# Second copies of high queries, high keys and positions: made by GpSimd inside SBUF in place of loads

## What was changed

For the heads after the first, four kinds of load go: the high half of the biased-for-position queries and that of the content queries into `qh` (2 pieces), the high keys into the upper half (1 piece), and both parts of the positions into the upper half (2 pieces, only where a new head's positions begin, every second of the 8). GpSimd makes them with copies of 64 partitions x 512 float16 from the other half of the partitions: 24 copies a head, 40 where positions are new, two in each of the tiles 6 to 25 of the head before. The remaining 10 pieces are loaded every 7 steps from step 8 on. TensorE waits for the count of these copies instead of for the loads that go.

```diff
--- before.py
+++ after.py
@@ -1966,6 +1966,7 @@
     RING = 12
     AHEAD = 6
     POS = 12
+    DUPS = 8
     W = seq + P
     LEAD = POS // QT
     VW = 2 * HD + 1
@@ -1997,7 +1998,7 @@
         const_in, zeros_made = m.sem("const_in"), m.sem("zeros_made")
         qc_in = [m.sem(f"qc_in{p}") for p in range(2)]
         qv_in = [m.sem(f"qv_in{p}") for p in range(2)]
-        qh_in = [m.sem(f"qh_in{p}") for p in range(2)]
+        repeated = m.sem("repeated")
         k_in = [m.sem(f"k_in{p}") for p in range(2)]
         v_in = [m.sem(f"v_in{p}") for p in range(2)]
         p_in = [m.sem(f"p_in{p}") for p in range(2)]
@@ -2016,6 +2017,19 @@
 
             return g // batches, g % batches
 
+        def keys_in(g):
+
+            return 48 * (g // 2 + 1) + (16 if g % 2 == 0 else 0)
+
+        def repeats(g, pieces):
+
+            skip = [2 * DUPS if e % batches else 0 for e in range(g + 1)]
+            return sum(5 * DUPS - skip[e] for e in range(1, g)) + max(pieces - skip[g], 0)
+
+        def places_in(h):
+
+            return 32 * (h // 2 + 1) + (32 if h % 2 == 0 else 0)
+
         def bank_of(n, i):
 
             return (2 * n + i) % 3
@@ -2066,23 +2080,19 @@
 
             def load_piece(g, i):
 
-                if i < 4:
+                if i < 2:
                     if g % batches == 0:
-                        load_place(g, i // 2, i % 2)
+                        load_place(g, 0, i)
+                elif i < 4:
+                    load_query(g, i - 2, 1, qv_sb, 3 - i, qv_in)
                 elif i < 6:
-                    load_query(g, i - 4, 1, qv_sb, 5 - i, qv_in)
+                    load_query(g, i - 4, 0, qc_sb, i - 4, qc_in)
                 elif i == 6:
-                    load_query(g, 0, 1, qh_sb, 0, qh_in)
+                    load_key(g, 0)
                 elif i == 7:
-                    load_query(g, 0, 0, qh_sb, 1, qh_in)
+                    load_key_low(g)
                 elif i < 10:
-                    load_query(g, i - 8, 0, qc_sb, i - 8, qc_in)
-                elif i < 12:
-                    load_key(g, i - 10)
-                elif i == 12:
-                    load_key_low(g)
-                else:
-                    load_value(g, i - 13)
+                    load_value(g, i - 8)
 
             def write_g(n):
                 t, c = n // QT, n % QT
@@ -2108,8 +2118,9 @@
                 for a in range(2):
                     sp.dma_start(p_sb[a * HD:(a + 1) * HD, 0, part, 2 + ahead.done:2 + seq],
                                  p_tab[part, 0, 0:HD, ahead.done:seq]).then_inc(p_in[0], 16)
-            for i in range(8, 15):
+            for i in range(4, 10):
                 load_piece(0, i)
+            load_key(0, 1)
             for n in range(N + 3):
                 last = n % QT == QT - 1
                 if n >= 3 and last:
@@ -2120,7 +2131,7 @@
                     read_pos(n - 3)
                 slot = n - POS
                 g, at = slot // per_head + 1, slot % per_head
-                if slot >= 0 and at % 7 == 1 and at // 7 < 16 and at > 7 and g < heads:
+                if slot >= 0 and at % 7 == 1 and at // 7 < 11 and at > 7 and g < heads:
                     if at // 7 == 1:
                         sp.wait_ge(weighed, per_head * (g - 1))
                     load_piece(g, at // 7 - 1)
@@ -2138,8 +2149,9 @@
                         pe.wait_ge(ahead.p_in, 64)
                     else:
                         pe.wait_ge(qv_in[g % 2], 32 * (g // 2 + g % 2))
-                        pe.wait_ge(qh_in[g % 2], 32 * (g // 2 + g % 2))
-                    pe.wait_ge(p_in[h % 2], 64 * (h // 2 + 1))
+                        pe.wait_ge(repeated, repeats(g, 4 * DUPS))
+                    if h == 0:
+                        pe.wait_ge(p_in[0], 64)
                 if n >= 1 and not low_rows:
                     pe.wait_ge(g_copied, n)
                 here, after = slice(i * P, (i + 1) * P), slice(i * P + 1, (i + 1) * P + 1)
@@ -2183,7 +2195,9 @@
                 g, i = t // tiles, t % tiles
                 if i == 0 and c == 0:
                     pe.wait_ge(qc_in[g % 2], 32 * (g // 2 + 1))
-                    pe.wait_ge(k_in[g % 2], 64 * (g // 2 + 1))
+                    pe.wait_ge(k_in[g % 2], keys_in(g))
+                    if g:
+                        pe.wait_ge(repeated, repeats(g, 5 * DUPS))
                 if n >= 1:
                     pe.wait_ge(added, n)
                 for half in range(2):
@@ -2351,12 +2365,43 @@
                     pool.wait_ge(g_out[QT - 1], 16 * j)
                 nc.gpsimd.tensor_copy(g_sb[:, seq:W], o_all[:, (j + LEAD) % 2, VW:VW + P]).then_inc(tail_made, 1)
 
+            def repeat(g, i):
+
+                h, _ = head_of(g)
+                part, chunk = divmod(i, DUPS)
+                lower, upper = slice(0, HD), slice(HD, 2 * HD)
+                cols = slice(chunk * (seq // DUPS), (chunk + 1) * (seq // DUPS))
+                if part < 2 and g % batches:
+                    return
+                pool.wait_ge(tail_made, min((g - 1) * tiles + i // 2 + 7 + LEAD, n_tiles))
+                if repeats(g, i):
+                    pool.wait_ge(repeated, repeats(g, i))
+                if part < 2:
+                    pool.wait_ge(p_in[h % 2], places_in(h))
+                    shifted = slice(cols.start + 2, cols.stop + 2)
+                    nc.gpsimd.tensor_copy(p_sb[upper, h % 2, part, shifted], p_sb[lower, h % 2, part, shifted]).then_inc(repeated, 1)
+                elif part == 2:
+                    pool.wait_ge(qv_in[g % 2], 32 * (g // 2 + g % 2))
+                    nc.gpsimd.tensor_copy(qh_sb[lower, g % 2, cols], qv_sb[upper, g % 2, cols]).then_inc(repeated, 1)
+                elif part == 3:
+                    pool.wait_ge(qc_in[g % 2], 32 * (g // 2 + 1))
+                    nc.gpsimd.tensor_copy(qh_sb[upper, g % 2, cols], qc_sb[lower, g % 2, cols]).then_inc(repeated, 1)
+                else:
+                    pool.wait_ge(k_in[g % 2], keys_in(g))
+                    nc.gpsimd.tensor_copy(k_sb[upper, g % 2, cols], k_sb[lower, g % 2, cols]).then_inc(repeated, 1)
+
             for j in range(LEAD):
                 tail(j)
             for t in range(n_tiles):
                 h, b = head_of(t // tiles)
                 if t + LEAD < n_tiles:
                     tail(t + LEAD)
+                g, step = t // tiles + 1, t % tiles - 6
+                if g < heads and 0 <= step < 5 * DUPS // 2:
+                    repeat(g, 2 * step)
+                    repeat(g, 2 * step + 1)
+                    if repeats(g, 2 * step + 2):
+                        pool.wait_ge(repeated, repeats(g, 2 * step + 2))
                 pool.wait_ge(ctx_made, t + 1)
                 pool.dma_start(ctx_out(b, h, t % tiles), o_out[:, t % 2, :]).then_inc(stored[t % 2], 16)
             for p in range(2):
```

## The program it belongs to

```python
content_score = jnp.einsum('bshd,bthd->bhst', q + u_bias, k)
pos_score = jnp.einsum('bshd,thd->bhst', q + v_bias, p)
pos_score = rel_shift(pos_score)
score = (content_score + pos_score) / np.sqrt(D).astype(np.float32)
attn = jax.nn.softmax(score, axis=-1)
ctx = jnp.einsum('bhst,bthd->bshd', attn, v).reshape(B, S, D)
```

## Baseline

| what | value |
|---|---|
| time, median of 3 runs | 4861.64 us (4843.07 to 4865.16) |
| the profiled execution: its time, its span | 4855.66 us, 4853.8 us |
| TensorE busy | 4387.0 us, 90% |
| VectorE busy | 3879.0 us, 80% |
| ScalarE busy | 3818.5 us, 79% |
| GpSimd busy | 737.7 us, 15% |
| attention of layer 1 in the trace | about 1062 to 4314 us |
| DMA in 1800 to 2400 us | busy share 0.99, 356 GB/s |

### Profiler output for the unedited kernel

The page is one execution under the profiler, slowest core; times in us unless marked ns, Lnnn a source line. Parts: engine busy times, 40 slices in busy tenths (PEclk is TensorE's granted clock), DMA queues, the critical chain, the costliest instruction groups (busy, mean ns, idle before and its releaser), DMA issues. The chain is left out here.

```text
span 4853.8 us, 128518 instructions
## 1 busy us (share of the span) xinstructions
PE 4387.0 (90%) x50568; PEld 2864.8 (59%) x50568; DVE 3879.0 (80%) x7472; ACT 3818.5 (79%) x4807; POOL 737.7 (15%) x996
## 2 busy tenths in 40 slices
PE   7889797869999999999999999999999999979996
PEld 4467565535556556656655665655565566656674
DVE  7689754858888888888888888888888888867676
ACT  3377553649999989999999999999999999964542
POOL 3255432530000000000000000000000000012120
PEclk9999999989999999999999999999999999989998
DMA  6787433789999999999999999999999999961112
GB/s 186 208 197 181 110 104 98 252 268 346 359 366 356 348 352 365 352 347 364 353 363 365 358 355 354 363 356 360 365 350 356 358 359 349 351 212 45 42 35 69
DMA packets 521375, 1368.60 MB, mean 282 GB/s; under 512 B 54080, under 2 KB 238528, under 8 KB 515968
## 3 DMA queue, kind: packets, MB, share of 16 engines
q1 hardware_dynamic: 494016, 1320.13, 77.4%
q0 software_dynamic: 18112, 32.56, 2.6%
q10 hardware_dynamic: 8704, 8.39, 0.9%
HBM read 707.53 MB, written 653.33 MB: 280 GB/s over the span
## 5 line engine op out<-in xcount | busy, mean ns | idle before, releaser
L2270 DVE TENSOR_TENSOR f_lo<-f_t_ps,f_hi 128x512 f16<-128x512 f32 x2048 | 1318.4, 686 | 330.0 <-ACT f_hi L2325 320.8
L2316 ACT ACTIVATE f_g<-f_g_ps 128x1024 f32<-128x1024 f32 x1024 | 1049.8, 1025 | 242.5 <-PE f_g_ps L2162 224.5
L2332 ACT ACTIVATE f_s<-f_s,f_neg_max 128x1024 f32<-128x1024 f32 x1024 | 1178.5, 1151 | 13.1 <-DVE f_neg_max L2262 12.6
L2325 ACT ACTIVATE f_hi<-f_t_ps 128x1024 f16<-128x1024 f32 x1024 | 1043.7, 1019 | 9.7 <-PE f_t_ps L2211 9.7
L2255 DVE CUSTOM_DVE_ANT_0 f_s<-f_s_ps,f_s,f_run_max 128x1024 f32<-128x1024 f32 x768 | 980.6, 1277 | 85.4 <-issue 74.4
L2211 PEld LDWEIGHTS f_t_ps<-f_id,f_s 64*128 64x128 f32 x16384 | 669.0, 139 | 247.9 <-issue 174.1
L2191 PE MATMUL f_s_ps<-f_k,f_qc 128*128 128x512 f16 x2048 | 622.5, 386 | 181.1 <-DVE f_run_max L2255 156.1
L2211 PE MATMUL f_t_ps<-f_id,f_s 64*128 64x64 f32 x16384 | 708.8, 225 | 9.4 <-DVE f_lo L2270 5.0
L2223 PE MATMUL f_o_ps<-f_v,f_hi 128*128 128x129 f16 x8192 | 664.4, 223 | 0.0
L2155 PE MATMUL f_g_ps<-first_p,first_qv 128*128 128x512 f16 (+1 forms) x2240 | 620.1, 366 | 27.8 <-DMA first_p<-p_tab 19.8
L2223 PEld LDWEIGHTS f_o_ps<-f_v,f_hi 128*128 128x128 f16 x8192 | 482.5, 98 | 69.4
(11 more groups left out here) (231 smaller groups left out, 5962.7 us busy)
## 6 DMA issues: line engine op xcount, KB each, us to landing
f_s<-g_tab SPq DMA_DIRECT2D x1024, 512.0 KB, 6.1
g_tab<-f_g SPq DMA_DIRECT2D x768, 512.0 KB, 5.3
g_tab<-f_g SPq DMA_DIRECT2D x256, 576.0 KB, 5.8
qk_t<-qkv_qk_o SPq DMA_DIRECT2D x32, 512.0 KB
q_tab<-tab_qo SPq DMA_DIRECT2D x16, 1024.0 KB, 5.1
win_q<-qk_t POOLq DMA_DIRECT2D x60, 256.0 KB, 7.8
win_v<-v_strips SPq DMA_DIRECT2D x64, 224.0 KB
v_strips<-qkv_v_o SPq DMA_DIRECT2D x128, 88.0 KB
```

The lines of the kernel that those rows point to most:

```text
L2270: nc.vector.tensor_tensor(by_half(lo_sb[:, n % 2])[:, half], t_ps[:, bank], by_half(hi_sb[:, n % 2])[:, half], ALU.subtract).then_inc(lo_h ...
L2316: nc.scalar.activation(g_sb[:, c * CH:(c + 1) * CH], g_ps[:], ACT.Copy).then_inc(g_copied, 1)
L2325: nc.scalar.activation(by_half(hi_sb[:, n % 2]), t_ps[:, first:second + 1:second - first], ACT.Copy).then_inc(hi_made, 1)
L2332: nc.scalar.activation(s_sb[:, n % RING], s_sb[:, n % RING], ACT.Exp, bias=neg_max[:, t % 2:t % 2 + 1], scale=sc).then_inc(exped, 1)
```

## Timing with the edit

Change in run time: -0.68%.

With the copies in place of the loads the kernel took 4825.14 us (median of 7 runs, 4813.82 to 4831.20), the kernel before 4861.64 us (median of 7, 4843.07 to 4865.19). The ratio is 0.9932, with a 95% interval of 0.9915 to 0.9949, so the change saved about 33 us, 0.7%.

The account below looks back on a forecast made before the run. It took ScalarE and TensorE (about 95% busy) and the DMA engines (97 to 99%) as nearly full, with loads lengthening steps. 4861.6 - 28, a little less for moved waits, gave 4835 us, range 4812 to 4866 us (8 in 10).

Parts of the forecast that it names:

- the loads are a price of the steps: In layer 1's attention, steps last 3.18 us with input loads and 3.05 us without; all loads together cost 93 us.
- a load is priced by its size: Attention input loads cost 1.04 us for each 512 KB, so removing 27 such loads gives 28 us.
- a second reading: 13 of 14 high-query loads were followed by VectorE add waits, 18.1 us; this reading makes the gain 38 us.
- a copy takes at most 1.2 us: Each of 216 added GpSimd copies takes at most about 1.2 us; GpSimd is idle for most of a 12 us tile.
- GpSimd doesn't slow VectorE: VectorE's add stays at 1273 to 1286 ns beside tail copies, so no slowing is expected; 0 to 8 us allowed.
- The way to the other side: GpSimd copies and VectorE hinder each other at SBUF, half of 259 us lost: 4964 us; slower by over 0.5% 0.09.

## Afterwards

### Why the prediction was right, and where it was not

The main cause of the measured 33 us: in the attention the 16 DMA engines are busy at 0.96 to 1.00 in nearly every stretch read, writing the position scores to HBM and reading them back. VectorE is ready to add such scores a median of 7.9 us after SyncE has issued their read. An input load of 512 KB on 64 partitions goes through the same engines, and the reads issued within 8 us behind it took a median of 8.3 us to land in the kernel before, the others 5.8; so VectorE's add waits for some of them, by up to 2.2 us. The change takes 27 of these loads away. The add's waits fell from 74.7 to 49.0 us and the attention became 30.0 us shorter. With the 27 loads put back whole and the copies kept, three tiles later, the kernel took 4856.59 us against 4858.45 before, ratio 1.0005: nothing of the gain was left. With the same loads cut to a sixteenth of their bytes and the copies in the same later place it took 4825.08 us, the whole gain.

- **That the loads are a price of the steps, though TensorE and ScalarE are nearly full.** Right. The prediction read it from steps of 3.18 us among loads and 3.05 us without, and put the 27 loads at 28 us and the whole at 4835 us. Measured were 33 us by the ratio and 4825.14 us, on the side to which it gave 0.54, faster by over 0.5%. Per removed load that is 33 / 27 = 1.2 us in place of 1.04. That it came so near is in part luck: one instruction more or less among the 118 counted without loads would have moved the 28 us by about 6.
- **That a load is priced by its size, so many us for each 512 KB.** This step failed, although its sum came near. Loads cut to half of their bytes cost about nothing: ratio 0.9929 with them, 0.9932 with none. Two halves three steps of the attention apart cost half of one whole, ratio 0.9965. What counts is whether the reads behind a load land before VectorE is ready, 7.9 us after their issue: behind the 27 whole loads they took a median of 8.9 us, and the adds waited 31.3 us for them; behind half loads 7.2 us, and 3.7; behind sixteenths 5.7 us, and 0.0. The mean over whole loads gave a fair sum only since the change removes whole loads.
- **That a second reading agreed: 18.1 us of VectorE's waits, 1.4 us for each load of the high queries.** Wrong reading. The rows of a tile put together who waited for any instruction that names it, and all 13 of these waits were for TensorE's products that read the high queries. With all 14 loads gone, 12.8 us in 7 waits still stood there. The number was near by luck: the adds whose reads were issued within 8 us behind one of these 14 loads did wait, 17.1 us in all, 1.2 us a load.
- **That a copy takes at most 1.2 us, and GpSimd has room for it.** Right: 0.61 us each, two in a tile of 12 us. With the copies and all loads together the ratio to before was 1.0005 (0.9993 to 1.0018), so they cost some 2 us, at most 9. Leaving 176 of them out brought nothing: 4837.82 us against 4858.45 before, ratio 0.9949.
- **That GpSimd doesn't slow VectorE, since the add is constant beside tail copies.** The forecast was right for the add, which reads one operand from PSUM, but its ground was not there: before the change only 1 of 253 tail copies ran beside an add, the others beside VectorE's subtraction. After the change 101 adds ran beside a copy, and the add took 1272 to 1286 ns. As a statement on VectorE it is too wide. With each copy made twice, the small step that sums the two halves of an output, both in SBUF, fell beside a copy 106 times of 256; its mean rose from 205 to 298 ns, the longest from 209 to 656 ns. The scaling that follows it rose from at most 256 to 519 ns. In the change the two copies of a tile overlap neither step, and the longest sum was 209 ns. The Trainium skill, page "SBUF — State Buffer", section "SBUF: two separate sides", states that VectorE and GpSimd share a pair of SBUF ports, which the first to start holds for its whole instruction, and that VectorE takes it in a two-port mode, or with two SBUF inputs against a GpSimd instruction that reads SBUF. By that rule the sum is held up and the add is not, and the trace agrees: 0.62 us against 0.20 for the sum, 1.27 us for the add beside a copy.
- **The way to the other side, 4964 us, if copies and VectorE hindered each other for half of the copies' time.** It didn't come: even 432 copies gave 4841.45 us, below the 4864.69 of the kernel before timed with it.

That all loads use the same DMA engines as the reads and writes is also what the Trainium skill states, page "DMA: Bandwidth & Descriptors", section "Issuing engines are not separate DMA queues": transfers run on the same 16 engines and interleave, whoever issued them. No run here issued the loads from another engine. Neither the issues nor their places in the queue were seen to cost anything by themselves: with 27 loads of a sixteenth of the bytes in the old places the kernel took 4825.08 us, as fast as with none.

What stays open: why leaving 176 copies out was 0.0017 slower than the change (the intervals overlap), why the second of two half loads three steps apart isn't free as the first is, and how much of the 30.6 us that VectorE was busier with doubled copies lies on the path; the attention was 3193.7 us long then, against 3183.4 in the change.

### What to carry to other kernels

Where a ring of writes and reads keeps the DMA engines full, an input load costs by the burst that it makes. Compare how long a read behind it takes to land with the time until its data is used. Ask first whether the load can be cut into pieces that fit this slack; with 27 loads cut in two, three steps apart, half of the gain was there with all bytes moved. Then ask whether its data is already in SBUF. When copies on GpSimd replace loads, place them where VectorE works from PSUM and keep them off its steps that work in SBUF alone. The wait that counts is that of the engine that uses the data; the queue's own waits were 100 us longer with the half loads than with none, and no time was lost.

### What the runs showed that was not expected

A load of 256 KB on 64 partitions among writes and reads that keep the DMA engines busy at 0.96 to 1.00 cost about nothing, and one of 512 KB in the same place cost 1.2 us: in the traces the VectorE add's waits are 53.5 us with the halves, 51.5 with sixteenths and 80.0 with whole loads. A busy share near 1 did not mean that each further byte costs time, as long as the read behind it landed before VectorE was ready.
